# A recurrent four-layer model on one core: two feed-forward stages recast as unrolled pipelines, and one attention job moved

## The edit

`ffn0` is one unrolled pipeline over 14 parts: four sequences of inputs, two groups of weights, eight pairs of tiles of hidden values. VectorE takes the block maximum of the absolute value and scales, masks out the exponent, makes an addend from it, and adds the addend; POOL subtracts it and multiplies by the scale. ScalarE's Abs and Sign are gone. TensorE and ScalarE work on other parts meanwhile. In `attention1` the weighing job of a pair stands earlier in TensorE's list, and one exponential ahead of one copy in ScalarE's. `ffn1` is unrolled, with two sequences taken abreast, waits by bank and by chunk, and loads waited for one by one.

```diff
@@ ffn0, taken out: the rounding, called for the weights and then twice in each of 4 rounds
-        def round_fp4(v, stepped, base, signed, sign_at, n):
-            a, q, lo = (z[:, 0:n] for z in (mag, acc, low))
-            blk = lambda z: z.rearrange("p (k e) -> p k e", e=BL)
-            sc = scale[:, 0:n // BL]
-            k = base
-            def step(m):
-                nonlocal k
-                k += 1
-                m.then_inc(stepped.sem, 1)
-                v.wait_ge(stepped.sem, k)
-            v.wait_ge(signed.sem, sign_at)
-            step(v.tensor_reduce(sc, blk(a), X, ALU.max))
-            step(v.tensor_scalar(sc, sc, 1.0 / 6.0, 1e-12, ALU.mult, ALU.max))
-            step(v.reciprocal(inverse[:, 0:n // BL], sc))
-            step(v.tensor_tensor(blk(a), blk(a), spread(inverse[:, 0:n // BL], 2, BL), ALU.mult))
-            step(v.tensor_scalar(q, a, 5.0, 2.0, ALU.is_gt, ALU.mult))
-            for mid in (3.5, 2.5):
-                step(v.scalar_tensor_tensor(out=q, in0=a, scalar=mid, in1=q, op0=ALU.is_gt, op1=ALU.add))
-            step(v.tensor_scalar(lo, a, 1.75, None, ALU.is_gt))
-            for mid in (1.25, 0.75, 0.25):
-                step(v.scalar_tensor_tensor(out=lo, in0=a, scalar=mid, in1=lo, op0=ALU.is_gt, op1=ALU.add))
-            step(v.scalar_tensor_tensor(out=q, in0=lo, scalar=0.5, in1=q, op0=ALU.mult, op1=ALU.add))
-            step(v.tensor_tensor(q, q, sgn[:, 0:n], ALU.mult))
-            step(v.tensor_tensor(blk(q), blk(q), spread(sc, 2, BL), ALU.mult))
...
-        with nc.Fori(0, BATCH) as b:
...
-                    act.activation(mag[:, 0:TPB * DIM], src[:, 0:TPB * DIM], ACT.Abs).then_inc(signed.sem, 1)
-                    act.activation(sgn[:, 0:TPB * DIM], src[:, 0:TPB * DIM], ACT.Sign).then_inc(signed.sem, 1)
...
@@ ffn0, put in
+    parts = {"x0": (0, 512), "x1": (512, 512), "wgu": (WGU, 2 * NH * DIM), "wd": (WD, HID), "x2": (1024, 512), "x3": (1536, 512)}
+    for k in range(UNITS):
+        parts[f"h{k}"] = (HD + 2 * k * HID, 2 * HID)
...
+                for name, (lo, size) in parts.items():
+                    a, c = A[:, lo:lo + size], C[:, lo:lo + size]
+                    src = a
+                    if name[0] == "x":
+                        src = xn[:, lo // DIM:(lo + size) // DIM, :].rearrange("p t c -> p (t c)")
+                    elif name[0] == "w":
+                        v.wait_ge(loaded, 5 * 16)
+                        v.wait_ge(zeroed, 2)
+                    else:
+                        k = int(name[1:])
+                        for t in (2 * k, 2 * k + 1):
+                            v.wait_ge(silued.sem, silued.at(t))
+                            v.tensor_tensor(hid(t), sil[:, t % 2, :], G[:, 2 * (t % 2) + 1, 0:HID], ALU.mult).then_inc(hid_in.sem, 1)
+                        v.wait_ge(hid_in.sem, hid_in.at(2 * k + 1))
+                    sc, inv = scale[:, lo // BL:(lo + size) // BL], inverse[:, lo // BL:(lo + size) // BL]
+                    step(v.tensor_reduce(sc, blocks(src), X, ALU.max, apply_absolute_value=True))
+                    step(v.tensor_scalar(sc, sc, 1.0 / 6.0, 1e-12, ALU.mult, ALU.max))
+                    step(v.reciprocal(inv, sc))
+                    step(v.tensor_tensor(blocks(a), blocks(src), spread(inv, 2, BL), ALU.mult))
+                    step(v.tensor_scalar(c.bitcast(U32), a.bitcast(U32), 0x7F800000, None, ALU.bitwise_and))
+                    step(v.tensor_scalar(c, c, 1.0, 1.5 * 2.0 ** 22, ALU.max, ALU.mult))
+                    v.scalar_tensor_tensor(out=a, in0=a, scalar=1.0 - 2.0 ** -24, in1=c, op0=ALU.mult, op1=ALU.add).then_inc(shifted.sem, 1)
...
+                for k, (name, (lo, size)) in enumerate(parts.items()):
+                    a, c = A[:, lo:lo + size], C[:, lo:lo + size]
+                    pool.wait_ge(shifted.sem, shifted.at(k))
+                    pool.tensor_tensor(a, a, c, ALU.subtract).then_inc(lessened.sem, 1)
+                    pool.wait_ge(lessened.sem, lessened.at(k))
+                    pool.tensor_tensor(blocks(a), blocks(a), spread(scale[:, lo // BL:(lo + size) // BL], 2, BL), ALU.mult).then_inc(rounded.sem, 1)
...
+                turn_x(0)
+                turn_gu(0)
+                turn_gu(1)
+                gate_up(0)
+                turn_d()
+                turn_x(1)
+                gate_up(1)
+                for k in range(UNITS):
+                    if k in (1, 3):
+                        turn_x((k + 3) // 2)
+                    if k + 2 < UNITS:
+                        gate_up(k + 2)
+                    turn_h(k)
+                    down(k)
...
@@ attention1, order of TensorE's jobs
@@ -1565,6 +1610,8 @@
                 order += [("score", n + 1, 3), ("score", n + 1, 2)]
             if 0 <= n < UNITS:
                 order += [("p", n, 0), ("p", n, 1)]
+            if 0 <= n - 1 < UNITS:
+                order.append(("weigh", n - 1, 0))
             if 0 <= n + 1 < UNITS:
                 order.append(("score", n + 1, 1))
             if 0 <= n < UNITS:
@@ -1574,7 +1621,7 @@
...
             if 0 <= n - 1 < UNITS:
-                order += [("weigh", n - 1, 0), ("R", n - 1, 0)]
+                order.append(("R", n - 1, 0))
             if 0 <= n + 2 < UNITS:
@@ attention1, ScalarE
                 for n in range(-4, UNITS + 4):
+                    if 0 <= n + 1 < UNITS:
+                        exps(n + 1, 3)
                     if 0 <= n < UNITS:
                         turned(n, 0)
                     if 0 <= n + 1 < UNITS:
-                        exps(n + 1, 3)
                         exps(n + 1, 2)
@@ ffn1
+    order = [("first", 0), ("first", 1), ("second", 0), ("second", 1), ("third", 0), ("third", 1), ("first", 2), ("last", 0),
+             ("first", 3), ("last", 1), ("second", 2), ("second", 3), ("third", 2), ("third", 3), ("last", 2), ("last", 3)]
...
-        with nc.Fori(0, BATCH) as b:
...
+                def claim(job):
+                    m = job_of[job]
+                    if m >= 8:
+                        kind, b, c = jobs[m - 8]
+                        done = {"first1": silued, "first2": gated, "second": gelu1, "third": gelu2, "last": y_in}[kind]
+                        pe.wait_ge(done.sem, done.at(b, c + 1))
+                    return bank[:, m % 8, :]
+                def first(b):
+                    if b == 0:
+                        pe.wait_ge(w_in, 2 * 16)
                     for c in range(C):
+                        for half, w in (("1", w1), ("2", w2)):
+                            pe.matmul(claim(("first" + half, b, c)), w[:, c * P:(c + 1) * P], xnT[:, b * SEQ:(b + 1) * SEQ], start=True, stop=True).then_inc(up, 1)
+                def hidden(kind, b, w, src, ready):
+                    for c in range(C):
+                        out = claim((kind, b, c))
+                        for k in range(C):
+                            if c == 0:
+                                pe.wait_ge(ready.sem, ready.at(b, k + 1))
+                            m = pe.matmul(out, w[:, k, c * P:(c + 1) * P], src[:, b % 2, k, :], start=(k == 0), stop=(k == C - 1))
+                        m.then_inc(up, 1)
...
+                        if kind == "first":
+                            m = job_of["first1", b, c]
+                            act.wait_ge(up, m + 1)
+                            if b >= 2:
+                                act.wait_ge(gated.sem, gated.at(b - 2, c + 1))
+                            act.activation(a1[:, b % 2, c, :], bank[:, m % 8, :], ACT.Silu, scale=sc[:, 0, c:c + 1]).then_inc(silued.sem, 1)
...
```

More of the change, by code:

```diff
@@ L1331, in ffn0 @@
     HC = [(c, min(P, HID - c)) for c in range(0, HID, P)]
+    NH = len(HC)
+    HL = HC[-1][1]
+    UNITS = TILES // 2
     u, ident, xn = g["u"], g["ident"], g["xn"]
-    MAXN = TPB * HID
+    WGU = TILES * DIM
+    WD = WGU + 2 * NH * DIM
+    HD = WD + HID
+    COLS = HD + TILES * HID
+    parts = {"x0": (0, 512), "x1": (512, 512), "wgu": (WGU, 2 * NH * DIM), "wd": (WD, HID), "x2": (1024, 512), "x3": (1536, 512)}
+    for k in range(UNITS):
+        parts[f"h{k}"] = (HD + 2 * k * HID, 2 * HID)
@@ L1334, in ffn0 @@
+    nth = {name: k for k, name in enumerate(parts)}
+    turns = ["x0", "gate", "up", "wd", "x1"]
+    for k in range(UNITS):
+        if k in (1, 3):
+            turns.append(f"x{(k + 3) // 2}")
+        turns += [f"h{k}a", f"h{k}b"]
+    turn_of = {name: k for k, name in enumerate(turns)}
     with Stage(nc, "f0") as st:
-        wgu = st.sb("wgu", [P, 2, len(HC), DIM])
-        wd = st.sb("wd", [P, HID])
+        A = st.sb("A", [P, COLS])
+        C = st.sb("C", [P, COLS])
+        scale = st.sb("scale", [P, COLS // BL])
+        inverse = st.sb("inverse", [P, COLS // BL])
@@ L1337, in ffn0 @@
         wguT = st.sb("wguT", [P, 2, HID])
[L1338 to L1346, removed]
+        wdT = st.sb("wdT", [P, NH, DIM])
+        xqT = st.sb("xqT", [P, BATCH, SEQ])
@@ L1391, in ffn0 @@
[L1391 to L1396, removed]
-        with nc.Block() as block:
```

(237 more changed lines are left out.)

119 lines of the change are left out of this document (22 added, 97 removed).

## The program it belongs to

```python
def fp4_quant_dequant(x):                      # first feed-forward, blocks of 16
    xb = x.reshape(shape[:-1] + (shape[-1] // BLOCK, BLOCK))
    scale = jnp.max(jnp.abs(xb), axis=-1, keepdims=True) / 6.0
    scale = jnp.maximum(scale, jnp.float32(1e-12))
    xn = xb / scale
    idx = jnp.searchsorted(_MID, jnp.abs(xn))  # _MID .25 .75 1.25 1.75 2.5 3.5 5
    q = _GRID[idx] * jnp.sign(xn) * scale      # _GRID 0 .5 1 1.5 2 3 4 6
    return q.reshape(shape)
# fp4_linear(x, w): einsum of the rounded x and the rounded w
gate = fp4_linear(x, w_gate)                   # 352 hidden
y = fp4_linear(x, w_up)
h = jax.nn.silu(gate) * y
return fp4_linear(h, w_down)

# second attention: causal softmax(q k / 64) v, 16 heads of 64, then w_u, b_u

# second feed-forward, 512 hidden; _tlin(x, w, s) = x w^T * s
h = jax.nn.silu(_tlin(x, w1_w, w1_s)) * _tlin(x, w2_w, w2_s)
h = jax.nn.gelu(_tlin(h, h1_w, h1_s), approximate=False)
h = jax.nn.gelu(_tlin(h, h2_w, h2_s), approximate=False)
return _tlin(h, w3_w, w3_s)
```

## The kernel as it stood

| what | value |
|---|---|
| time, median of 3 | 4454.21 us |
| the profiled execution: time, span | 4464.67 us, 4463.0 us |
| busy share of the span: PE, DVE, ACT, POOL | 84%, 65%, 55%, 51% |
| `ffn0`: its first instruction (POOL, MEMSET f_wgu) | 301.41 us |
| `ffn0`: last copy of the second round's result | 436.16 us |
| second attention: last addition | 1033.92 us |
| `ffn1`: first matmul, last product of VectorE | 1051.77 us, 1230.38 us |
| mean granted TensorE clock, 400 to 420 us | 0.67 |
| the same, 1060 to 1080 us | 1.00 |

### Profiler output for the unedited kernel

The page is one execution under the profiler, slowest core; times in us unless marked ns, Lnnn a source line. Parts: engine busy times, 40 slices in busy tenths (PEclk is TensorE's granted clock), DMA queues, the critical chain, the costliest instruction groups (busy, mean ns, idle before and its releaser), DMA issues. The chain is left out here.

```text
span 4463.0 us, 101112 instructions
## 1 busy us (share of the span) xinstructions
PE 3750.9 (84%) x40099; PEld 2554.7 (57%) x40109; DVE 2919.9 (65%) x6557; ACT 2452.5 (55%) x5024; POOL 2271.0 (51%) x2200
## 2 busy tenths in 40 slices
PE   7962378887879998999999999999999999658886
PEld 4542245553446564666666666666666666556665
DVE  3335544441046564888888888888888888528885
ACT  2221145552235454666766666676667667526775
POOL 1000000000012122988888888888888888227773
PEclk9975589999979898999999999999999999779998
DMA  0000000000000001211211211211211111111010
GB/s 19 2 7 0 0 21 1 1 1 27 0 7 2 1 2 34 65 39 42 62 42 40 64 39 41 66 38 42 63 41 38 42 42 38 31 49 38 21 23 20
DMA packets 103241, 128.41 MB, mean 29 GB/s; under 512 B 38232, under 2 KB 55680, under 8 KB 101888
## 3 DMA queue, kind: packets, MB, share of 16 engines
q1 hardware_dynamic: 102784, 122.05, 10.2%
HBM read 31.95 MB, written 3.54 MB: 8 GB/s over the span
## 5 line engine op out<-in xcount | busy, mean ns | idle before, releaser
L398 POOL TENSOR_TENSOR t_inv<-t_ssq,half 128x8 f32<-128x8 f32 x448 | 779.6, 1743 | 94.9 <-DVE t_ssq L673 75.0
L449 PE MATMUL t_wa<-t_w_qkv,t_resid 128*128 128x512 f32 x1344 | 693.3, 615 | 60.2 <-DMA t_b<-in_L_ffn_b 56.6
L409 POOL TENSOR_TENSOR t_ra<-t_qn,t_rot 128x512 f32<-128x512 f32 x448 | 569.6, 1271 | 84.5 <-DVE t_qn L680 75.8
L598 ACT ACTIVATE t_p<-t_p 128x384 f32<-128x384 f32 (+1 forms) x448 | 241.6, 539 | 498.7 <-DVE t_p L697 489.7
L706 DVE TENSOR_TENSOR t_ra<-t_ra,t_rb 128x512 f32<-128x512 f32 x448 | 314.1, 723 | 119.1 <-POOL t_rb L411 118.9
L478 PEld LDWEIGHTS t_T<-ident,t_p 128*96 128x96 f32 (+1 forms) x1792 | 192.5, 129 | 312.4 <-ACT t_p L598 280.0
L410 POOL TENSOR_TENSOR t_rb<-t_qn,t_rot 128x256 f32<-128x256 f32 x448 | 363.7, 812 | 0.0
L411 POOL TENSOR_TENSOR t_rb<-t_qn,t_rot 128x256 f32<-128x256 f32 x448 | 338.0, 754 | 0.0
L449 PEld LDWEIGHTS t_wa<-t_w_qkv,t_resid 128*128 128x128 f32 x1344 | 212.3, 192 | 178.9 <-issue 148.9
L671 DVE TENSOR_REDUCE t_ssq<-t_sq 128x8 f32<-128x512 f32 x448 | 304.9, 681 | 13.6 <-ACT t_sq L590 10.1
L486 PE MATMUL t_T<-ident,t_ra 128*128 128x128 f32 x1792 | 268.7, 278 | 42.2 <-ACT t_gg L637 32.1
(11 more groups left out here) (414 smaller groups left out, 8382.2 us busy)
## 6 DMA issues: line engine op xcount, KB each, us to landing
t_v<-t_vn SPq DMA_DIRECT2D x192, 198.0 KB, 2.6
t_v<-t_vn SPq DMA_DIRECT2D x248, 132.0 KB, 2.4
t_v<-t_vn SPq DMA_DIRECT2D x144, 66.0 KB, 1.9
t_w_qkv<-in_L_ffn_Wqkv SPq DMA_DIRECT2D x6, 1536.0 KB
t_v<-t_nothing SPq DMA_DIRECT2D x48, 66.0 KB, 1.9
t_w_o<-in_L_ffn_Wo SPq DMA_DIRECT2D x6, 512.0 KB
f_h<-t_L_ffn_h_w SPq DMA_DIRECT2D x2, 1024.0 KB, 8.1
t_w<-in_L_ffn_W SPq DMA_DIRECT2D x6, 341.0 KB
```

The lines of the kernel that those rows point to most:

```text
L398: pool.tensor_tensor(inv[:, n % 2, r, :], ssq[:, n % 2, r, :], g["half"][:, 0:8], ALU.pow).then_inc(inved.sem, 1)
L409: pool.tensor_tensor(ra[:, n % 2, r], qn[:, r], spread(cos, 1, 8), ALU.mult).then_inc(cosd.sem, 1)
L449: pe.matmul(bank, resid[:, b, lo:lo + P], w_qkv[:, l % 2, at:at + 512], start=True, stop=True).then_inc(wa_up.sem, 1)
```

## Expected

The prediction took three stages to run one after another between barriers, so their savings add: 4454 - 144 (first feed-forward) - 28 (second feed-forward) - 26 (second attention) = 4256 us, range 4225 to 4290.

## Measured

Run time went down by 5.4%.

The kernel now takes 4214.35 us (median of 4 runs, 4211.67 to 4217.86) against 4453.23 us (4447.52 to 4461.76) beside it: a ratio of 0.9463, 95% interval 0.9445 to 0.9480, 239 us less. The forecast was 4256 us with a range of 4225 to 4290, so the direction was right and the gain larger than the range held.

What follows compares the result with a forecast made beforehand.

Steps and rivals of the forecast that it cites:

- First feed-forward, forecast 144 us: First feed-forward: the stage was to fall from about 244 us to 100 us, 144 less.
- an old round of 54.5 us: First feed-forward before: a round of 54.5 us was called nearly all one chain of dependent VectorE steps, other engines idle.
- 67 us of VectorE work: First feed-forward: eight hidden parts at 5.5 us, four input parts at 3.8 and the weights at 8, on VectorE.
- 20 us for VectorE's waits for POOL: First feed-forward: 20 us added for VectorE waiting on POOL's passes, after one VectorE addition that lasted 1.74 us.
- Filling and draining: First feed-forward: 13 us added to the new stage for filling and draining the pipeline.
- TensorE at the low clock: First feed-forward: TensorE at the low clock would need about as much as the stage's 100 us.
- Second attention, forecast 26 us: Second attention: moving the weighing earlier saves 51 us in 32 pairs, about half comes back, leaving 26 less.
- the wait of 1.59 us for exponentials: Second attention: TensorE waits 1.59 us per pair before a score; the weighing, 2.4 us, now fills it, 51 us in 32 pairs.
- about half comes back: Second attention: the weighing used to cover copies ahead of the next banks, so about half of 51 us returns.
- Second feed-forward, forecast 28 us: Second feed-forward: the gaps of four rounds go and the start comes slightly earlier, 28 us less together.
- The gaps of the four rounds: Second feed-forward: a round takes 44.7 us and holds 38 us of full-clock matmuls; the gaps of four rounds are 27 us.
- the start: Second feed-forward: a slightly earlier start, put at 1 us, on top of the 27 us of gaps.

## Review

### Why the prediction fell short: the mechanisms held, what comes back was priced too high

The kernel became 239 us faster, where 198 were forecast. The main cause of the outcome is the first feed-forward, which went from 244 to 85 us. There VectorE and the other engines took turns, and the change shortened VectorE's share and kept it filled. The new rounding put alone into the old loop saved 62.6 us of that stage. The remaining 98 us came with the pipeline, in which VectorE works for 76 us with no gap above 0.05 us. That they are overlap rests on the traces: in the old loop with the new rounding VectorE still stood for 24.7 of the first round's 39.4 us. The barriers and copies that the pipeline also drops were not tested apart.

**First feed-forward, forecast 144 us, measured 161.** The forecast called an old round of 54.5 us nearly all VectorE steps with the other engines idle. This was a misreading: VectorE was busy for 30.9 us of it, TensorE for 16.6 and ScalarE for 10.6. It did not enter the sum, which was added up from the new kernel's work.

The forecast summed 67 us of VectorE work from durations of the kernel before. With POOL's passes cut to 16 columns VectorE's chain took 65.8 us, so this term was right. It then added 20 us for VectorE's waits for POOL, from one addition of 1.74 us in the kernel before. The waits were 10.2 us. The failed step was to price VectorE's waits by that one long addition, without asking which step would be running: about 6 us of lengthening fell in the inputs and weights, and in the eight hidden parts only 0.5 to 0.6 us each. In a hidden part VectorE begins with products that read PSUM and with a reduction, which did not lengthen. The short scale step began at 342.56, between POOL's passes (340.82 to 342.50 and 342.58 to 343.99), and took its plain 0.19 us. Only the product at 343.25 waited, for 0.61 us, and so in seven of the eight parts; in the first the scale step waited 0.52.

The Trainium skill, page "SBUF — State Buffer", section "Who interferes with whom", says that a VectorE instruction with two SBUF inputs contends with a GpSimd instruction that reads SBUF, that one in a two-port mode contends with GpSimd too, that the engine which issues first shuts the other out for its whole instruction, and that a VectorE instruction with at most one SBUF input outside these modes is not held up. The trace agrees: beside POOL's pass the product lengthens (0.89 to 1.50 us at 343.25) and so does the scale step (0.18 to 0.82 at 305.27), while the reduction of 704 columns stays at 0.89. That the scale step, which has one SBUF input, runs in a two-port mode is not shown here.

Filling and draining were put at 13 us and came to 8.7, from VectorE's last step to the last copy. VectorE started at once, and TensorE was not the limit. The forecast remarked that TensorE at the low clock would need as much time as VectorE. Its granted clock was 1.00, the 2.4 GHz level, from 340 to 360 us, where it was busy for 17.4 of the 20 us; over an old round the mean was 0.59, with 16.6 of 54.5 us busy. It was low at both ends: 0.50, the 1.2 GHz level, from 300 to 320 us, where TensorE was busy for 2.6 us, and 0.50 again from 376 us on, behind a wait of 2.8 us for POOL. In this drain the last product's 12 matmuls took 2.93 us, and 1.60 in the run with the short passes, at 1.00.

These two terms, 9.8 and 4.3 us too high, and 1.2 of VectorE's own work make 15.3 of the 16.7 us; the rest lies between the last copy and the gating product.

**Second attention, forecast 26 us, measured 43.** That the weighing (2.4 us) fills the wait of 1.59 us for exponentials was right. Taken alone it gave 12.73 us a pair, the same as the whole change. The failed step was "about half comes back". Moving the weighing uncovered a wait of only 0.31 us, for ScalarE's copy of 256 columns that lasts 0.39 us. So a pair in the middle of the stage takes 1.31 us less. From the first pair's reciprocals to the last pair's it took 377.7 us instead of 416.2, 38.5 less; the other 4.6 us lie ahead of the first pair, and no run says how much of them is the reordering. The half was a guess and no sum. The old timeline had the copy: it ended at 808.00 us, 0.23 behind the start of the weighing at 807.77, and this much of it the weighing had covered.

**Second feed-forward, forecast 28 us, measured 37.** The gaps of the four rounds were put at 27 us, from 38 us of matmuls in a round; TensorE was busy for 39.0 of 44.65 us, which makes 22.7. From the first matmul to the addition behind the stage the change saved 24.3. The failed term is the start, put at 1 us and measured at 12.4: the first matmul came 6.6 us behind the attention instead of 19.0. The kernel before had waited for ten loads, and its SyncE spent 8.4 us on issuing the four column loads of scales behind the large weights. With every load waited for again the first matmul came 17.7 us behind the attention and the stage took 10.7 us more. With the scales issued last again, and the waits as changed, it took 4.0 us more. The last 1.3 us of the start were not tested.

The three misses had one sign. The two prices guessed without a row of their own, half of the attention's wait and 1 us of earlier start, made some 28 us of the 43. The range of 4225 to 4290 was set around the sum and left no room for all the allowances being too high at once.

### What to carry to other kernels

When a serial chain on one engine is spread over a pipeline, sum that engine's own steps and add only the waits that the new order really makes: lay the other engine's passes beside the chain, step by step, before pricing a collision. When a job is moved to fill a wait, what comes back is the time left of the copy that it used to cover, and the old timeline shows that copy's place and length. A stage's start deserves a term of its own: look at which load its first instruction really needs, and at what stands ahead of the small loads in the issuing queue.

### What the runs showed of the hardware

In this stage small scattered loads cost their issuer far more behind large ones. The changed kernel issues the four column loads of scales ahead of the three large weights, the kernel before behind them. SyncE's timeline after, then before:

```profile
832.64 0.98 SPq L1930 DMA_DIRECT2D f_sc<-in_L_ffn_w_s  x2
833.66 1.63 SPq L1930 DMA_DIRECT2D f_sc<-in_L_ffn_h_s  x2
...
1038.96 5.14 SPq L1871 DMA_DIRECT2D f_sc<-in_L_ffn_w_s  x2
1044.17 3.22 SPq L1871 DMA_DIRECT2D f_sc<-in_L_ffn_h_s  x2
```

Ahead of the large weights the four take 2.6 us, behind them 8.4. The changed kernel with only this order put back took 8.6 us for them, from 836.20 to 844.80. Why the issuer is slower there no run shows.

A wait between VectorE and POOL depends on the moment at which an instruction begins. With POOL as busy as ever, a scale step that began between two passes took 0.19 us. Another, in the part of the down weights, took 1.45 us at 315.31, while POOL's pass over 768 columns lasted until 316.73; with POOL's passes cut to 16 columns the same step took 0.18.
